# First bias term of an attention step: its wait on the accumulating additions of the last step lowered by one addition

## The chip, the cores and the metric

The kernel runs on one core of a Trainium2 chip. Its engines are TensorE (PE in the profile; its weight loads are PEld), VectorE (DVE), ScalarE (ACT), GpSimd (POOL) and SyncE (SP), which work through instruction streams of their own and wait for one another on semaphores. The metric is the device time of one execution in microseconds (us), the median of a few runs. Three runs of the kernel before gave 3738.53, 3739.90 and 3739.94 us, a median of 3739.9 us.

## The reference

One decoder layer on x of shape 4 x 256 x 128 in float32: causal self-attention, then four layers of cross-attention with feed-forward on a context of 1601 positions, then a mixture of experts, with layer norms after each. Nearly all of the time goes into the cross-attention:

```
def _attention(x, src, dist, bias, Wq, Wk, Wv, Wo, Wth, bth, Wto, bto):
    q = jnp.einsum('bfd,dnh->bfnh', x, Wq) * H ** (-0.5)
    k = jnp.einsum('btd,dnh->btnh', src, Wk)
    v = jnp.einsum('btd,dnh->btnh', src, Wv)
    hbias = jax.nn.relu(dist[..., None] @ Wth + bth)
    qs_bias = (hbias @ Wto + bto)[..., 0]
    logits = jnp.einsum('btnh,bfnh->bnft', k, q)
    logits = logits + bias + qs_bias[:, None]
    w = jax.nn.softmax(logits, axis=-1)
    ...
```

There are 16 heads, 256 queries and 1601 keys, 4 batches and 4 layers. The bias `qs_bias` depends on batch and layer, but not on the head: for each of the 256 x 1601 places it is a sum over 32 hidden units of relu(dist * weight + offset) * weight. The change concerns the making of that sum.

## The kernel before, in words

**Steps, pairs, units.** A step is one batch of one layer; 16 steps, s = 0 to 15, follow each other. A step has 8 pairs of heads (p), each pair 4 units (k), and so 32 units (u = 4p + k): one head and 128 queries each. A unit on TensorE is 12 matmuls of scores (L670), transposes of the probabilities of the unit before (L494), and, in turn, the product with the values (L705, every second unit), the projections of the next pair (L651 the q·k weights, L657 the values, L678), the output projection (L624) and the feed-forward of the step before. The first pair of a step is p = 0.

**What VectorE does in a unit.** It adds the bias to the scores and takes the row minimum in two pieces, of 1200 and 401 keys (`unit_add`, L1240). It adds one bias term of the *next* step for the first 128 queries itself (`bias_term`, L1007, with a relu from ScalarE, L836). It copies or adds whatever TensorE has ready in bank 6 (`copy6`: L1190 the attention outputs, L1197 the residual stream `xcur`). Then it makes the bias term of the next step for the *other* 128 queries (`make_term`, L1012), into one of two buffers, `relu[:, k % 2, BY_DMA]`: units with even u use buffer 0, odd u buffer 1. In every second unit it then copies the q·k weights (`copy_qk`, L1222 and L1224). All this stands in one stream in the order of the code, so what stands behind a waiting `make_term` waits with it.

**Who adds the made terms.** GpSimd issues an accumulating DMA for each (`add`, L448): relu buffer onto `sums[:, parity, BY_DMA]`, in two halves of keys (0 to 799, 800 to 1600) that have a semaphore each, `added[0]` and `added[1]`. Each half waits until the same half of the addition before has landed, so the additions form two chains. A step's sum has 33 additions (`CHAINED`): the mask row first (`maskb`), then u = 0 to 31. The 32 terms of the first sum are made during self-attention (`CHAINED_FIRST`). So the count `16 * (CHAINED_FIRST + s * CHAINED)` says that every addition up to the last of the sum of step s, that of u = 31 made in step s - 1, has landed.

**What waits for the additions.** Two places of the cross-attention on VectorE wait on `added`: the code before `make_term`, which overwrites a buffer (L1313), and the code before `unit_add` of unit 2 in a step, the first to read the half of the sum that the DMAs make, which waits for the full count of that sum (L1281). A term of unit u waits, from u = 2 on, for the addition of unit u - 2, which used the same buffer. On SyncE the load of the mask row for a later step waits on it too, at p = 1.

A step s < 15 begins on VectorE with `unit_add` of u = 0, then `begin_sum` (L1017), `bias_term` (L1007, with the mask as start), then `make_term` of u = 0; the `begun` of `begin_sum` is what GpSimd waits for before it issues the mask's addition. Step 15 makes no terms.

Of the kernel before, what the change touches and what calls it, by code (L numbers as in the profile page):

```python
# [55 lines left out]
def bank6_slots(G):  # L56
    s, p = divmod(G, PAIRS)
    slots = [[], [], [], []]
    if s >= 1 and p in (2, 3):
        slots[0].append(("XN2" if p == 2 else "H1", s - 1))  # L60
        slots[2].append(("H0" if p == 2 else "Y", s - 1))
    if p == 6 and s < STEPS - 1:
        slots[2].append(("XN1", s + 1))
    if s == STEPS - 1 and p >= PAIRS - 2:
        for half in range(2):
            slots[2 * half].append(("XL"[p - PAIRS + 2] + str(half), s))
    if G >= 1:
        slots[1].append(("PVb", G - 1))
        slots[2].append(("O", G - 1))
    slots[3].append(("PVa", G))  # L70
    return slots
# [18 lines left out]
CHAINED = HID + 1  # L90
CHAINED_FIRST = HID
# [32 lines left out]
def build(nc, d):  # L124
    with ExitStack() as ctx:
# [63 lines left out]
        def sems(*names):  # L189
            return [sem(n) for n in names]  # L190

        (made, coef_set, begun, x_back, wo_zero) = sems("made", "coef_set", "begun", "x_back", "wo_zero")
        added = sems("added0", "added1")
# [768 lines left out]
        def _(dve):  # L962
# [9 lines left out]
            def norm_stats(src, width, before):  # L972

                for t in range(width):
                    last = v.bn_stats(bn[:, t, :], src(t))
                link(last)
                apart(dve)
                for t in range(width):
                    last = v.bn_aggr(mv[:, t, :], bn[:, t, :])
                link(last)  # L980
                v.tensor_scalar(vv[:, 0:width], mv[:, 0:width, 1], before, None, ALU.add).then_inc(var_ready, 1)  # L981
# [33 lines left out]
            def begin_sum(n, slot):  # L1015

                v.tensor_scalar(sums[:, n % 2, BY_DMA, :], slot[:, BY_DMA], line[:, at(n)], level[:, at(n)],  # L1017
                                ALU.mult, ALU.add).then_inc(begun, 1)
# [134 lines left out]
            def tokens(ts, x):  # L1153

                ts = list(ts)
                at = slice(ts[0], ts[-1] + 1)
                n = B + NORMS * STEPS - 1 + (0 if ts[0] == 0 else 3)
                half = 0 if ts[0] == 0 else 1
                of_x = lambda i: xs[:, ts[i] // FT, ts[i] % FT, :]
                of_acc = lambda i: acc[:, ts[i], :]  # L1160
                to_x2 = lambda i: x2[:, ts[i], :]
                if x == 0:
                    dve.wait_ge(x_written, B + STEPS - 1 + half)
                    norm_stats(of_x, len(ts), 0.0)
                elif x == 1:
                    norm_rest(n, of_x, len(ts), 1e-6, to_x2, mo_n)
                    dve.wait_ge(mo_n, half + 1)
                elif x == 2:
                    dve.wait_ge(x_back, 16)
                    link(v.tensor_tensor(acc[:, at], x2[:, at], x_sa.rearrange("p (t d) -> p t d", d=D)[:, at], ALU.add))  # L1170
                    norm_stats(of_acc, len(ts), 1e-5)
                else:
                    norm_rest(n + 1, of_acc, len(ts), 0.0, to_x2, mo_x)
                    dve.wait_ge(mo_x, half + 1)
                    link(v.tensor_copy(acc[:, at], x2[:, at]))
# [53 lines left out]
            def unit_add(s, u, k):  # L1229

                n = s * UNITS + u

                if n >= 2:
                    dve.wait_ge(turned, groups_turned(s, u - 1) + 4)
                for c, (lo, hi) in enumerate(((0, CUT), (CUT, T))):
                    dve.wait_ge(scores, 2 * n + (c + 1))
                    if c == 1:
                        dve.wait_ge(scored, 2 * n + 3)
                    apart(dve)
                    v.tensor_tensor_reduce(  # L1240
                        out=chunked(prob[:, k % 2, lo:hi], c),
                        in0=psum[:, 0:3, 0:WIDE] if c == 0 else psum[:, 3, 0:hi - lo],
                        in1=chunked(sums[:, s % 2, k // 2, lo:hi], c), scale=1.0, scalar=BIG if c == 0 else nmA[:, k:k + 1],
                        op0=ALU.add, op1=ALU.min, accum_out=(nmA if c == 0 else nm)[:, k:k + 1]).then_inc(scored, 1)

            def invert_sums(G):

                dve.wait_ge(exped, 4 * (G + 1))
                v.reciprocal(rinv[:], rsum[:, G % 2, :]).then_inc(rinv_done, 1)
# [10 lines left out]
            def end_attention(s):  # L1260
                norm_rest(B + NORMS * s + (2 if s < STEPS - 1 else 3), middle, FT, 1e-6, lambda t: xn[:, t, :], xn_done)
                dve.wait_ge(ffn_ld, 16 * 4 * (s // B + 1))
                link(v.tensor_tensor(xmid[:], xcur[:], bf2[:].rearrange("p (o c) -> p o c", o=1).to_broadcast([P, FT, D]),
                                     ALU.add))

            def pair(s, p, G):
                more = s < STEPS - 1
                slot = dist[:, (s + 1) % 2]
                for k in range(4):
                    u = 4 * p + k  # L1270
                    n = (s + 1) * HID + u
                    tasks6 = bank6_slots(G)[k]
                    for task in tasks6:
                        if task[0] in FIRST:
                            copy6(task)
                    if p == 0:
                        if k == 0:
                            dve.wait_ge(term_done, HID * (s + 1) + 2)
                        elif k == 2:
                            for i in range(2):  # L1280
                                dve.wait_ge(added[i], 16 * (CHAINED_FIRST + s * CHAINED))  # L1281
                    unit_add(s, u, k)
                    if s == STEPS - 1 and p in (4, 5) and k % 2 == 0:
                        tokens(range(DONE), 2 * (p - 4) + k // 2)
                    if k == 1 and G >= 1:
                        invert_sums(G - 1)
                    if p == 0 and k == 0 and more:
                        dve.wait_ge(dist_ld, 16 * (s + 2))
                        begin_sum(s + 1, slot)
                        dve.wait_ge(nmask_done, s + 2)  # L1290
                    if p == 0 and k == 3:
                        if s >= 1:
                            dve.wait_ge(six_copied, SIX["O", G - 1] + 1)
                        norm_stats(middle, FT, 1e-5 if s == 0 else 0.0)
                    elif p == 5 and k == 3 and more:
                        dve.wait_ge(x_written, s + 2)
                        norm_stats(lambda t: xs[:, (s + 1) % B, t, :], FT, 0.0)
                    if more:
                        bias_term(n, k % 2, u == 0, [0], (s + 1) % 2)
                    if p == 1 and k == 1:  # L1300
                        if s >= 1:
                            end_attention(s - 1)
                        else:
                            norm_rest(B, middle, FT, 0.0, lambda t: xs[:, B - 1, t, :], x_written)
                    elif p == 6 and k == 1 and more:
                        norm_rest(B + NORMS * s + 1, lambda t: xs[:, (s + 1) % B, t, :], FT, 1e-6,
                                  lambda t: xn[:, t, :], xn_done)
                    for task in tasks6:
                        if task[0] not in FIRST:
                            copy6(task)  # L1310
                    if more:
                        for i in range(2):
                            dve.wait_ge(added[i], 16 * (CHAINED_FIRST + s * CHAINED + (u if u >= 2 else 0)))  # L1313
                        make_term(n, k % 2, slot)
                    if k == 1 and G < GROUPS - 1:
                        copy_qk(G + 1)
                    if p == LINE_PAIR and k == 3 and more:
                        dve.wait_ge(term_done, n + 3)
                        link(add_line(s + 1, 0, slot))
                    elif p == LINE_PAIR + 1 and k == 3 and s < STEPS - 2:  # L1320
                        negate_mask(s + 2)
                    if p == PAIRS - 1 and k == 2 and more:
                        split_low(s + 1, (s + 1) % 2)
# [128 lines left out]
```

## Time and profile before

| | |
|---|---|
| median of three runs | 3739.9 us |
| profiled execution | 3739.84 us |
| its span, first to last instruction | 3738.0 us |
| busy TensorE matmuls / weight loads | 97% / 90% of the span |
| busy VectorE / ScalarE / GpSimd | 87% / 76% / 27% |
| mean granted TensorE clock | 0.981 of full |

The profile is that of one execution. Between its span and its own time lie 1.84 us. A row of the timeline gives the start of a piece of work in us from the start of the span, its duration, engine, source line, operation, what is written and read, and how many instructions were merged into the row; in brackets at the end stands the idle time of the engine before it and what ended that. Steps 0 to 14 of the cross-attention, those that make terms, take from about 248 to 3412 us of the span.

### The profile page before, as it was taken

To read this page: it belongs to the slowest core of one execution; us is meant where nothing else is said; L and a number is where in the kernel's file an instruction comes from. 1 tells how busy PE (TensorE), PEld (TensorE's weight loads), DVE (VectorE), ACT (ScalarE), POOL (GpSimd) and SP (SyncE) were. 2 spreads that over 40 slices of the span, in tenths; PEclk is the share of its full clock that TensorE was granted. 3 is DMA by queue.
4 is the path that set the end of the run, shared out by engine and by line. 5 is a ranking of instruction groups with operands and counts; after the bars stand their busy time and mean duration, and the time that the engine had idled before them with its cause. 6 is when DMAs were issued, how large, how long until landed. Compare 5 with 4: busy or idle time off the path is not lost. (4 is left out here: it accounts for less than half of the span.)

```text
span 3738.0 us, 80918 instructions
## 1 busy us (share of the span) xinstructions
PE 3618.4 (97%) x32334; PEld 3362.3 (90%) x32334; DVE 3235.8 (87%) x5405; ACT 2842.7 (76%) x4496; POOL 1016.8 (27%) x1129
## 2 busy tenths in 40 slices
PE   5889999999999999999999999999999999999998
PEld 4779999999999999999999999999999999999975
DVE  6889899898898989989888989989889989987547
ACT  4668878788787878787787878878777877877543
POOL 1332222223222323322222222223222232221004
PEclk7789999999999999999999999999999999999999
DMA  7888878878777878888787887878777877874100
GB/s 184 170 165 170 153 146 167 152 153 161 155 150 158 158 152 161 154 157 158 155 151 154 159 153 154 163 152 160 155 151 155 162 153 153 156 131 96 40 14 6
DMA packets 236215, 541.67 MB, mean 145 GB/s; under 512 B 27841, under 2 KB 89793, under 8 KB 235841
## 3 DMA queue, kind: packets, MB, share of 16 engines
q0 software_dynamic: 151776, 432.06, 64.1%
q1 hardware_dynamic: 84064, 104.44, 9.3%
q8 instruction: 258, 4.23, 0.5%
q14 instruction: 117, 0.95, 0.1%
HBM read 99.15 MB, written 5.24 MB: 28 GB/s over the span
## 5 line engine op out<-in xcount | busy, mean ns | idle before, releaser
L448 POOL DMA_DIRECT2D sums<-relu x1024 | 906.7, 933 | 2367.3 <-DVE relu L1012 1558.7
L890 ACT ACTIVATE probT<-banks 128x512 f32<-128x512 f32 (+1 forms) x2048 | 938.5, 515 | 635.5 <-PE banks L494 635.0
L670 PE MATMUL banks<-ctxT,qk_sb 128*128 128x400 f32 (+1 forms) x6144 | 1250.3, 352 | 3.8 <-DVE nmA L1240 3.1
L670 PEld LDWEIGHTS banks<-ctxT,qk_sb 128*128 128x128 f32 x6144 | 1090.8, 189 | 8.3 <-DVE nmA L1240 4.1
L494 PE MATMUL banks<-ident,prob 128*128 128x128 f32 (+1 forms) x6848 | 959.2, 279 | 17.3 <-ACT probT L890 4.6
L1007 DVE SCALAR_TENSOR_TENSOR sums<-relu,slope,sums 128x1601 f32<-128x1601 f32 x497 | 933.2, 1878 | 0.0
L879 ACT ACTIVATE prob<-prob,nm 128x1601 f32<-128x1601 f32 x512 | 840.3, 1641 | 78.5 <-DVE nm L1240 75.7
L494 PEld LDWEIGHTS banks<-ident,prob 128*128 128x128 f32 (+1 forms) x6848 | 788.8, 142 | 117.2 <-issue 46.8
L1240 DVE CUSTOM_DVE_ANT_0 prob<-banks,sums 128x1200 f32<-128x1200 f32 x512 | 719.8, 1406 | 201.0 <-PE banks L670 113.5
L836 ACT ACTIVATE relu<-dist,neg_knot 128x1601 f32<-128x1601 f32 x512 | 840.8, 1643 | 42.7 <-DVE sums L1007 32.1
L705 PE MATMUL banks<-probT,value 128*64 128x128 f32 (+1 forms) x13312 | 783.6, 274 | 17.6 <-DVE xcur L1197 17.4
L705 PEld LDWEIGHTS banks<-probT,value 128*64 128x64 f32 (+1 forms) x13312 | 721.7, 137 | 85.9 <-issue 58.8
L1012 DVE TENSOR_SCALAR relu<-dist,knot,slope 128x1601 f32<-128x1601 f32 x512 | 567.5, 1108 | 52.4 <-DMA sums<-relu 52.2
L657 PE MATMUL banks<-wpair,ctxT_in 128*128 128x128 f32 x3072 | 409.0, 276 | 3.4 <-ACT value L900 0.7
L1240 DVE CUSTOM_DVE_ANT_0 prob<-banks,sums,nmA 128x401 f32<-128x401 f32 x512 | 325.5, 636 | 89.8 <-issue 89.8
L657 PEld LDWEIGHTS banks<-wpair,ctxT_in 128*128 128x128 f32 x3072 | 383.6, 192 | 15.6 <-DVE qk_sb L1224 8.0
L900 ACT ACTIVATE value<-banks 128x512 f32<-128x512 f32 x384 | 231.3, 602 | 2.7 <-PE banks L657 2.7
L1197 DVE SCALAR_TENSOR_TENSOR xcur<-banks,rinv,xcur 128x128 f32<-128x128 f32 x480 | 145.8, 346 | 5.2 <-PE banks L624 0.6
L651 PE MATMUL banks<-xnT,wpair 128*128 128x256 f32 x512 | 132.6, 382 | 0.0
L624 PE MATMUL banks<-wo,outT 128*128 128x256 f32 x512 | 131.8, 380 | 0.4 <-DVE outT L1190 0.4
L440 POOL TENSOR_TENSOR sd<-vv,half 128x2 f32<-128x2 f32 (+2 forms) x41 | 59.9, 1461 | 254.4 <-DVE vv L981 254.4
L879 ACT ACTIVATION_READ_ACCUMULATOR prob<-prob,nm 128x1 f32 x512 | 101.3, 198 | 0.0
(158 smaller groups left out, 1980.9 us busy)
## 6 DMA issues: line engine op xcount, KB each, us to landing
sums<-relu POOLq DMA_DIRECT2D x512, 400.5 KB, 5.6
sums<-relu POOLq DMA_DIRECT2D x512, 400.0 KB, 4.2
dist<-in_fside SPq DMA_DIRECT2D x16, 1601.0 KB, 9.6
wpair<-products SPq DMA_DIRECT2D x128, 128.0 KB, 2.7
maskb<-in_mask SPq DMA_DIRECT2D x16, 800.5 KB, 6.3
ctxT_in<-in_ctxT SPq DMA_DIRECT2D x16, 800.5 KB, 6.0
wpair<-in_wv SPq DMA_DIRECT2D x128, 64.0 KB, 3.4
wo<-in_wo SPq DMA_DIRECT2D x256, 32.0 KB, 3.1
```

What stands on the lines that cost most here:

```text
L448: nc.gpsimd.dma_start(sums[:, parity, BY_DMA, lo:hi], buf[:, lo:hi], accum_op=ALU.add).then_inc(added[i], 16)
L494: return nc.tensor.transpose(out, in_, ident[0:k, 0:k])
L657: last = mat(ps[:, i * P:(i + 1) * P], ctxT_in[:, t * P:(t + 1) * P], wpair[:, at % 2, 2, :], start=True, stop=True)
L670: last = mat(psum[:, 3 * c + i, 0:z - a], qk_sb[:, parity, qp, k % 2, (k // 2) * P:(k // 2 + 1) * P].bitcast(F32R), ctxT[:, s % 2, cp, a:z ...
L705: last = mat(psum[h * HD:(h + 1) * HD, 6, 0:P], value[0:m, at % 2, t, h * HD:(h + 1) * HD], probT[0:m, h, t, :], start=(t == 0), stop=(t = ...
L836: fun(relu[:, buf, tiles], slot[:, tiles], ACT.Relu, bias=neg_knot[:, at(n)]).then_inc(relu_done, 1)
L879: fun(prob[:, k % 2, :], prob[:, k % 2, :], ACT.Exp, scale=-1.0, bias=nm[:, k:k + 1], accum_out=rsum[:, parity, k:k + 1]).then_inc(exped, 1)
L890: last = fun(probT[0:m, (u - 1) % 2, ts[0]:ts[-1] + 1, :], psum[0:m, 4 + g % 2, 0:len(ts) * P].rearrange("p (t q) -> p t q", q=P), ACT.Copy)
L900: fun(value[:, G % 2, ts[0]:ts[-1] + 1, :], psum[:, bank, :].rearrange("p (t q) -> p t q", q=P), ACT.Copy).then_inc(seven_copied, 1)
L1007: last = v.scalar_tensor_tensor(out=sums[:, half, ft, :], in0=relu[:, buf, ft, :], scalar=slope[:, at(n)], in1=start, op0=ALU.mult, op1=AL ...
L1012: v.tensor_scalar(relu[:, buf, BY_DMA, :], slot[:, BY_DMA], knot[:, at(n)], slope[:, at(n)], ALU.max, ALU.mult).then_inc(made, 1)
L1240: v.tensor_tensor_reduce(out=chunked(prob[:, k % 2, lo:hi], c), in0=psum[:, 0:3, 0:WIDE] if c == 0 else psum[:, 3, 0:hi - lo], in1=chunked ...
```

## The change

```
                     if more:
                         for i in range(2):
-                            dve.wait_ge(added[i], 16 * (CHAINED_FIRST + s * CHAINED + (u if u >= 2 else 0)))
+                            dve.wait_ge(added[i], 16 * (CHAINED_FIRST + s * CHAINED + (u if u >= 2 else u - 1)))
                         make_term(n, k % 2, slot)
```

For u = 1 and for u of 2 and more the value is as before. For u = 0 it is lower by 16: the first term of a step waits no longer for the addition of unit 31 of the step before, which reads buffer 1, but for the one of unit 30, which reads buffer 0, the buffer that this term overwrites. Fifteen instructions wait on a lower value, one in each of steps 0 to 14. No instruction is added, taken away or moved on any engine, and the wait of unit 1 still names the addition of unit 31.

## Rows read from the trace of the kernel before

**Rows 1.** The page's busy time: engine, busy us (share), instructions.
```profile
PE 3618.4 (97%) x32334; PEld 3362.3 (90%) x32334; DVE 3235.8 (87%) x5405; ACT 2842.7 (76%) x4496; POOL 1016.8 (27%) x1129
```

**Rows 2.** VectorE's waits from 250 to 3412 us: total us, times, longest.
```profile
DVE relu L1012 <- DMA sums<-relu: 41.8, 22, 3.7
```

**Rows 3.** Timeline of VectorE, two later terms that waited (units 19 of steps 0, 12).
```profile
377.05 1.11 DVE L1012 TENSOR_SCALAR relu<-dist,knot,slope 128x1601 f32<-128x1601 f32 x1 [0.44 <-DMA sums<-relu]
...
2910.79 1.11 DVE L1012 TENSOR_SCALAR relu<-dist,knot,slope 128x1601 f32<-128x1601 f32 x1 [0.22 <-DMA sums<-relu]
```

**Rows 4.** Timeline of VectorE, first pair of step 1.
```profile
459.85 1.88 DVE L1007 SCALAR_TENSOR_TENSOR sums<-relu,slope,maskb 128x1601 f32<-128x1601 f32 x1
464.01 1.11 DVE L1012 TENSOR_SCALAR relu<-dist,knot,slope 128x1601 f32<-128x1601 f32 x1 [2.28 <-DMA sums<-relu]
...
469.25 1.10 DVE L1012 TENSOR_SCALAR relu<-dist,knot,slope 128x1601 f32<-128x1601 f32 x1
...
475.53 1.25 DVE L1197 SCALAR_TENSOR_TENSOR xcur<-banks,rinv,xcur 128x128 f32<-128x128 f32 x4
476.69 1.11 DVE L1012 TENSOR_SCALAR relu<-dist,knot,slope 128x1601 f32<-128x1601 f32 x1
...
484.54 1.41 DVE L1240 CUSTOM_DVE_ANT_0 prob<-banks,sums 128x1200 f32<-128x1200 f32 x1 [0.58 <-issue]
```

**Rows 5.** Timeline of GpSimd, the additions around the same start of step 1.
```profile
461.69 0.86 POOL L448 DMA_DIRECT2D sums<-maskb  x1 [2.91 <-DMA sums<-relu]
464.19 1.06 POOL L448 DMA_DIRECT2D sums<-maskb  x1 [1.65 <-DMA sums<-relu]
...
473.90 0.88 POOL L448 DMA_DIRECT2D sums<-relu  x1 [1.55 <-DMA sums<-relu]
```

**Rows 6.** Timeline of TensorE, first pair of step 1 and first row after.
```profile
454.49 2.44 PE L670 MATMUL banks<-ctxT,qk_sb 128*128 128x400 f32 x12
...
473.19 2.44 PE L670 MATMUL banks<-ctxT,qk_sb 128*128 128x400 f32 x12
476.83 3.06 PE L705 MATMUL banks<-probT,value 128*64 128x128 f32 x52 [1.21 <-DVE xcur L1197]
...
482.11 0.43 PE L670 MATMUL banks<-ctxT,qk_sb 128*128 128x400 f32 x1
```

**Rows 7.** Timeline of TensorE's weight loads, unit 2 of step 1.
```profile
471.73 0.86 PEld L657 LDWEIGHTS banks<-wpair,ctxT_in 128*128 128x128 f32 x7 [0.55 <-DVE qk_sb L1224]
```

**Rows 8.** Timeline of TensorE, first scores of pairs 4 and 5, step 1.
```profile
562.51 2.42 PE L670 MATMUL banks<-ctxT,qk_sb 128*128 128x400 f32 x12
...
588.19 0.60 PE L670 MATMUL banks<-ctxT,qk_sb 128*128 128x400 f32 x2
```

**Rows 9.** TensorE's waits over the whole span: total us, times, longest.
```profile
PE banks L705 <- DVE xcur L1197: 17.4, 15, 1.3
```

**Rows 10.** Timeline of VectorE, terms of units 0 and 2, step 9.
```profile
2154.53 1.11 DVE L1012 TENSOR_SCALAR relu<-dist,knot,slope 128x1601 f32<-128x1601 f32 x1 [3.74 <-DMA sums<-relu]
...
2167.21 1.11 DVE L1012 TENSOR_SCALAR relu<-dist,knot,slope 128x1601 f32<-128x1601 f32 x1
```

**Rows 11.** Timeline of TensorE, first scores of pairs 0 and 1, step 9.
```profile
2143.56 2.44 PE L670 MATMUL banks<-ctxT,qk_sb 128*128 128x400 f32 x12
...
2172.63 0.62 PE L670 MATMUL banks<-ctxT,qk_sb 128*128 128x400 f32 x2
```

**Rows 12.** Timeline of GpSimd, second half of unit 1's addition, step 9.
```profile
2164.35 0.87 POOL L448 DMA_DIRECT2D sums<-relu  x1 [1.63 <-DMA sums<-relu]
```

**Rows 13.** Timeline of VectorE, terms of units 0 and 2, step 0.
```profile
257.85 1.11 DVE L1012 TENSOR_SCALAR relu<-dist,knot,slope 128x1601 f32<-128x1601 f32 x1 [1.71 <-DMA sums<-relu]
...
269.23 1.12 DVE L1012 TENSOR_SCALAR relu<-dist,knot,slope 128x1601 f32<-128x1601 f32 x1
```

**Rows 14.** Timeline of GpSimd, second half of unit 1's addition, step 0.
```profile
269.40 1.06 POOL L448 DMA_DIRECT2D sums<-relu  x1 [3.46 <-DMA sums<-relu]
```

**Rows 15.** Timeline of TensorE, scores of unit 2, step 0.
```profile
260.34 2.97 PE L670 MATMUL banks<-ctxT,qk_sb 128*128 128x400 f32 x10 [1.92 <-DVE nmA L1240]
```

More of the change, by code:

```diff
@@ L1312, in pair @@
                         for i in range(2):
-                            dve.wait_ge(added[i], 16 * (CHAINED_FIRST + s * CHAINED + (u if u >= 2 else 0)))
+                            dve.wait_ge(added[i], 16 * (CHAINED_FIRST + s * CHAINED + (u if u >= 2 else u - 1)))
                         make_term(n, k % 2, slot)
```

## The prediction

> **What bounds the kernel now.** I read the busy times first. TensorE stands at 3618.4 us of matmuls, 97% of the span [rows 1], so it sets the pace, and a wait elsewhere counts only as far as TensorE comes to wait for it. The waits of VectorE come second: `make_term` (L1012) sat idle 22 times for a landing of an accumulating DMA while the steps ran, 41.8 us in all, 3.7 at most [rows 2]. Fifteen of the 22 are the first term of a step. The other seven are terms of units 18 to 21, from 0.44 us in step 0 to 0.22 in step 12 [rows 3], 3.5 us together; the change does not touch them. So the waits that it can touch are 41.8 - 3.5 = 38.3 us, 1.71 of them in step 0 [rows 13] and 36.6 in steps 1 to 14.
>
> The third question is whether TensorE pays for them. In step 1 VectorE is free at 459.85 + 1.88 = 461.73 and starts the term at 464.01, after a wait of 2.28 [rows 4]. TensorE needs 482.11 - 454.49 = 27.62 us from the first scores of this pair of heads to the first of the next [rows 6]. Pairs 4 to 7 have the same kinds of work and take 588.19 - 562.51 = 25.68 [rows 8], so the first pair is 1.94 long. The rows show where: a weight load waits 0.55 for VectorE's copy of the q·k weights [rows 7], and the product with the values waits 1.21 for `xcur`, also VectorE's [rows 6]. That second wait comes 15 times in the whole span, 17.4 us in all [rows 9], about one per step.
>
> Step 9 has the longest wait, 3.74 [rows 10], and its first pair takes 2172.63 - 2143.56 = 29.07 [rows 11], 3.39 too long. So 2.28 of wait goes with 1.94 lost, 3.74 with 3.39: in both the loss is the wait less 0.35. The wait reaches TensorE one for one, past 0.35 us of slack.
>
> **What the change removes.** The term of u = 0 then waits for the addition of u = 30 alone. GpSimd issued both halves of u = 31's addition before it fell idle at 461.69 - 2.91 = 458.78 [rows 5], and it issues a half only when the same half of the addition before has landed; so u = 30 was in by then, and VectorE comes at 461.73. The wait falls to nothing, with 2.9 us to spare. Nothing is added on any engine: the cost side is waits that come nearer.
>
> **What is late next on VectorE.** Unit 1's term waits for u = 31, as before. It starts now at 469.25 [rows 4], would be ready at 469.25 - 2.28 = 466.97, and the second half of u = 31 was in by 464.19, when GpSimd issues the mask's second half on it [rows 5]: 2.8 us clear. Unit 2's term waits for u = 0's addition. It would be ready at 476.69 - 2.28 = 474.41 [rows 4]; that addition was in by 473.90, when the second half of u = 1's goes out [rows 5]. Clear by 0.5, but u = 0's landing does not come earlier by itself, because it hangs on the chain of additions and not on VectorE. In step 9 the same sum gives 2167.21 - 3.74 = 2163.47 [rows 10] against 2164.35 [rows 12]: 0.9 late by the issue. Of the steps after 0 six come out late by the landings, by 0.1 to 0.6 us, step 9 the latest. Step 0 is the bad one: 269.23 - 1.71 = 267.52 [rows 13] against 269.40 [rows 14], so most of its 1.71 returns two units later.
>
> **What TensorE gets.** With VectorE 2.28 earlier in step 1, `xcur` is ready at 475.53 + 1.25 - 2.28 = 474.50 [rows 4]. TensorE wants it at 476.83 - 1.21 = 475.62 [rows 6], and by the 0.55 of the earlier wait [rows 7] sooner, at 475.07. That is 0.6 in hand, so both waits go, and the whole 1.94. The return at unit 2 comes behind `xcur` in VectorE's stream, so it does not bring these waits back; it delays units 3 and 4, where VectorE has 0.58 idle in step 1 [rows 4]. I charge 0.7 us for all of steps 1 to 14, between 0 (all hidden) and 2.4 (the six sums, all paid).
>
> **One effect on the additions.** GpSimd took 1.06 us to issue the mask's second half at 464.19 and 0.86 for the first [rows 5]; the long one ran beside the term of u = 0, 464.01 to 465.12 [rows 4], and ended 0.13 behind it. By the Trainium skill's page "SBUF — State Buffer", section "SBUF: two separate sides", VectorE in a two-port mode and GpSimd exclude each other on a shared port for a whole instruction, so GpSimd cannot write DMA descriptors meanwhile; the trace agrees here by its 0.13. The term now falls on 461.73 to 462.84, beside the issue at 461.69, and leaves the later one free. By the row as it stands that is 0.2 us off the second half, whose landing comes last; by the rule alone the first half would end 0.4 later, at 462.96, and if that half came to decide the landing, up to 0.4 x 15 = 6 us would return. I leave the term out of the sum and keep the 6 us in the range.
>
> **The sum.** Steps 1 to 14: 36.6 - 14 x 0.35 = 31.7. Step 0: TensorE's largest loss there is 1.92 for the row minimum of unit 1 [rows 15], right behind the wait, and it would go; but VectorE is held again at unit 2. Between 0 and 1.71 I take 1.0, nearer the upper end, since TensorE can run ahead of that second wait. Returned at unit 2: 0.7. Together 31.7 + 1.0 - 0.7 = 32.0, and 3739.84 - 32.0 = 3707.8 of the profiled execution's own time. The median of the three runs is 0.06 from that, so it stands for both. The forecast is 3708 us, 3703 to 3713 by itself (0.35 slack gone or doubled: 5 us either way).
>
> **Rivals.**
> - *No change, 3740 us.* The wait would be covered by TensorE's own work. For it speaks that TensorE is busy 97% [rows 1], 119.6 us idle in the whole span. Against it: the length of the first pair follows the wait one for one [rows 4, 6, 10, 11], and 17.4 us of those 119.6 are the 15 waits for `xcur` [rows 9]. The Trainium skill's "Perfetto Trace Analysis", section "Identifying the Most-Contended Engine", says that matmul busy time is no measure of headroom, since matmuls are pipelined; the trace agrees, with 1.94 us lost in a pair that reads as busy. Chance 0.04.
> - *Half comes back at unit 2, about 3722 us.* If the additions of the mask and u = 0 run 1 to 2 us later than now, unit 2's term waits 1.5 or so in most steps; past the 0.58 of idle that is some 0.9 x 15 = 14 us returned. For it: step 0 shows the full return, and landings scatter. Against: 14 steps are late by 0.6 or less. Chance 0.13.
> - *The whole wait comes back, 3701.5 us.* If even the 0.35 is paid somewhere later in the step, all of 38.3 us go. Chance 0.05.
> - *Slower, about 3764 us.* One mechanism: terms and issues collide. A full hold lasts as long as a term plus its tail, 1.11 + 0.13 = 1.24. Four issues in series (mask and u = 0, two halves each) could be held, 5.0 us; u = 0 lands then at 478.9, unit 2's term, ready at 474.41, waits 4.5, which is 2.2 more than the wait removed; less 0.58 idle, 1.6 x 15 = 24 us lost. It decides from the point where u = 0 lands 2.8 us later than now (0.5 in hand and 2.28). Against it: terms of two units lie 5.2 us apart [rows 4], so one series cannot be hit four times. Chance 0.02.
>
> **How the numbers follow.** The forecast's own chance is 0.76. Under 0.2% (7.5 us) a measurement of this kernel can't tell from no change. Faster by more than that: 0.76 + 0.13 + 0.05 = 0.94; within it 0.04; slower 0.02. The range that should hold the time 8 times in 10 reaches from 3702, near the whole wait, to 3719, which takes in the 6 us of held issues and a part of the second rival.
>
> **What the profile after would show.** The first term of a step without idle time before it, and VectorE's total for L1012 near 41.8 - 38.3 = 3.5 us plus what appears at unit 2 (1 to 5 us, step 0 foremost). The row of TensorE waiting for `xcur` 15 times gone. First pairs of steps 1 to 14 at 25.7 to 26.2 us. Wrong would be: waits of over 1 us at unit 2 in most steps; first pairs still 27 long though VectorE does not wait (then `begin_sum` and the norm statistics in that pair are the load, and not the wait); or other pairs of the step growing by what the first gives back.

## The result, and the profile after

The changed kernel took 3714.1 us in the median of four runs (3707.05 to 3716.38), the kernel before 3739.9 beside it. The ratio is 0.9929, with an interval of 0.9911 to 0.9946: 20 to 33 us faster, 25.8 by the medians. The forecast was 3708 us, between 3702 and 3719.

The profiled execution took 3716.2 us, its span 3714.4. Busy times have hardly moved against [rows 1]; what has gone is idle time. The page's busy times after:

```profile
PE 3612.8 (97%) x32334; PEld 3366.4 (91%) x32334; DVE 3236.5 (87%) x5405; ACT 2843.2 (77%) x4496; POOL 1040.1 (28%) x1129
```

The waits after, VectorE's and TensorE's, answer to [rows 2] and [rows 9] (total us, times, longest):

```profile
DVE relu L1012 <- DMA sums<-relu: 11.9, 17, 2.3
...
PE banks L705 <- DVE xcur L1197: 2.8, 3, 1.2
```

So 41.8 us became 11.9, and 17.4 became 2.8. None of the 17 is a first term of a step: eight are terms of unit 2 (3.1 us), seven of units 18 to 21 (4.7), and two, which the forecast did not have, are terms of unit 5 (2.33 in step 4, 1.84 in step 7).

The first pair of step 1 on VectorE after, to lay beside [rows 4] (timeline rows, as there):

```profile
461.70 1.88 DVE L1007 SCALAR_TENSOR_TENSOR sums<-relu,slope,maskb 128x1601 f32<-128x1601 f32 x1
463.49 1.11 DVE L1012 TENSOR_SCALAR relu<-dist,knot,slope 128x1601 f32<-128x1601 f32 x1
...
475.17 1.24 DVE L1197 SCALAR_TENSOR_TENSOR xcur<-banks,rinv,xcur 128x128 f32<-128x128 f32 x4
476.33 1.11 DVE L1012 TENSOR_SCALAR relu<-dist,knot,slope 128x1601 f32<-128x1601 f32 x1
...
484.44 1.41 DVE L1240 CUSTOM_DVE_ANT_0 prob<-banks,sums 128x1200 f32<-128x1200 f32 x1 [0.84 <-issue]
```

The term follows `bias_term` without a gap (461.70 to 463.49, where [rows 4] have 459.85 to 464.01), and from there to `xcur` 11.68 us pass, as before (11.52). TensorE in the same pair, beside [rows 6] and [rows 8]:

```profile
456.34 2.44 PE L670 MATMUL banks<-ctxT,qk_sb 128*128 128x400 f32 x12
...
474.38 2.43 PE L670 MATMUL banks<-ctxT,qk_sb 128*128 128x400 f32 x12
476.75 3.06 PE L705 MATMUL banks<-probT,value 128*64 128x128 f32 x52
...
482.02 2.42 PE L670 MATMUL banks<-ctxT,qk_sb 128*128 128x400 f32 x12
```

The product with the values has no wait before it, and the pair takes 482.02 - 456.34 = 25.68 us, to the hundredth what [rows 8] give for a later pair. The first pairs of steps 1 to 14 take 25.70 in the mean. Step 9, which had 29.07 [rows 11], is now like the others:

```profile
2132.34 2.44 PE L670 MATMUL banks<-ctxT,qk_sb 128*128 128x400 f32 x12
...
2158.02 1.16 PE L670 MATMUL banks<-ctxT,qk_sb 128*128 128x400 f32 x5
```

From step 1 on a step lasts 208.9 to 209.0 us from first scores to first scores where it lasted 210.8 to 212.2, with two exceptions: step 4 takes 211.37 and step 7 takes 210.71, those with the wait at unit 5. Set out by stages, from the first scores of steps 0 and 15 in the profiled executions:

| us | before | after | after, second profile (experiment 1) |
|---|---|---|---|
| span's start to step 0 | 247.8 | 251.2 | 246.2 |
| steps 0 to 14 | 3163.0 | 3135.0 | 3130.4 |
| step 15 and the rest | 327.3 | 328.2 | 327.6 |
| span | 3738.0 | 3714.4 | 3704.1 |

Against the forecast's sum, which took 32.0 us off the steps, the first profile after has 28.0 in the steps, 4.0 less, and a start 3.4 us later, in code that the change does not touch; against its own second profile the steps lack 4.6.

### The profile page after: what moved, and what is told of

Its sections match the earlier page's. It is cut to its first block, busy times and chain, and to the rows that moved or that the text cites. A ratio compares the mean times of both kernels' runs of the same rounds, so it can differ in the third digit from the quotient of the medians.

```text
span 3714.4 us, 80918 instructions
## 1 busy us (share of the span) xinstructions
PE 3612.8 (97%) x32334; PEld 3366.4 (91%) x32334; DVE 3236.5 (87%) x5405; ACT 2843.2 (77%) x4496; POOL 1040.1 (28%) x1129
## 4 chain that ended last, share of the span: by engine, by line
PE 43%; ACT 7%; issue 1%; DVE 0%; POOL 0%; POOLq 0%; ACTq 0%; DVEq 0%
PE banks L670 14%; PE banks L705 11%; PE banks L494 10%; ACT probT L890 3%; PE banks L657 3%; ACT prob L879 2%; ACT relu L836 2%; PE banks L624 2%; PE banks L651 2%; PE banks L759 1%; ACT value L900 1%; PE banks L629 0%; PE banks L636 0%; PE banks L678 0%; DVE dist L989 0%
## 5 line engine op out<-in xcount | busy, mean ns | idle before, releaser
L448 POOL DMA_DIRECT2D sums<-relu x1024 | 918.9, 941 | 2321.5 <-DVE relu L1012 1408.2
L440 POOL TENSOR_TENSOR sd<-vv,half 128x2 f32<-128x2 f32 (+2 forms) x41 | 70.2, 1713 | 254.5 <-DVE vv L981 254.5
```

Of the source, the lines that this page charges most:

```text
L448: nc.gpsimd.dma_start(sums[:, parity, BY_DMA, lo:hi], buf[:, lo:hi], accum_op=ALU.add).then_inc(added[i], 16)
```

## Experiments

**1. The changed kernel again, five runs.** No edit. The question was what moves between executions of one program.

> The changed kernel once more, unaltered, for a second profile and five more times. In the first profile the steps got 28 us shorter, but the self-attention ahead of them ended 3.4 us later, with TensorE's granted clock at 0.50 between 240 and 250 us (0.79 before). Theory (the waits): first pairs of steps 1 to 14 take 25.7 us again, steps are 27 to 33 us shorter together, and the spread of the times (3707 to 3716) goes with the mean granted clock: near 0.984 the time is about 3707, near 0.981 about 3716. Rival (landings): the spread comes from terms of units 2 and 5 that wait by chance for an addition, 2 us each, with the clock the same in all runs.

Measured: 3710.9 us (3705.94 to 3712.47), before beside it 3740.5, ratio 0.992 (0.9906 to 0.9933). VectorE's waits for landings in the steps:

```profile
DVE relu L1012 <- DMA sums<-relu: 3.4, 7, 0.7
```

No wait at unit 5, every step from 1 on 208.9 to 209.0 us long, and 3163.0 - 3130.4 = 32.6 us gained in the steps. The start lies 5.0 us earlier than in the first profile after. TensorE's granted clock just ahead of it differs (windows of before, of after and of this run; columns: us, TensorE busy (instructions), granted clock, DMA share, GB/s):

```profile
240.00:250.00 10.00, 8.74 (x52) 0.79 1.03 212
```

```profile
240.00:250.00 10.00, 9.45 (x43) 0.50 1.00 201
```

```profile
240.00:250.00 10.00, 7.75 (x55) 1.00 0.97 208
```

The clock is at the lower level, 1.2 GHz, for all of this window in after, at 2.4 GHz for all of it here, and in before it changes within. With the lower level go more busy time and fewer matmuls. The two executions of one program differ here, so the change is not what does it. It is not the whole of the 5.0 us: matched one by one, VectorE's terms of self-attention are already 2.4 us apart at 238 us, and 2.6 arise in this window. Whether the clock alone makes them was not isolated: over the five runs a higher mean clock does not order the times (three runs at 0.983 spread from 3705.9 to 3711.8).

**2. The changed wait in steps 0 to 7 alone.**

```
- ... (u if u >= 2 else u - 1)
+ ... (u if u >= 2 else u - 1 if s < 8 else 0)
```

> The change in steps 0 to 7 alone; steps 8 to 14 keep the old wait. Theory (each step's wait costs that step): first pairs of steps 1 to 7 take 25.7 us, those of steps 8 to 14 27.6 to 29 us, as in the kernel before; the gain is that of the first eight steps, 16.0 us of steps 1 to 7 and 1 to 1.5 of step 0, so about 3723 us, 3719 to 3729 with the clock's spread. Rival (the gain is no matter of the single steps, but of where the whole run falls against loads or the clock): first pairs are alike in all steps, or the time is near 3710 or near 3740.

Measured: 3723.6 us (3718.56 to 3728.66), ratio 0.9953 (0.994 to 0.9967). Steps 1 to 7 take 208.9 to 209.1 us, steps 8 to 14 210.8 to 212.0. TensorE's first scores of pairs 0 and 1, steps 7 and 8:

```profile
1707.00 2.44 PE L670 MATMUL banks<-ctxT,qk_sb 128*128 128x400 f32 x12
...
1732.68 0.60 PE L670 MATMUL banks<-ctxT,qk_sb 128*128 128x400 f32 x2
...
1915.88 2.42 PE L670 MATMUL banks<-ctxT,qk_sb 128*128 128x400 f32 x12
...
1943.49 0.80 PE L670 MATMUL banks<-ctxT,qk_sb 128*128 128x400 f32 x3
```

25.68 where the wait is lowered, 27.61 where it is not. The seven steps 8 to 14 have 17.67 us of waits at unit 0 and are 15.16 longer than seven of 208.95: the loss is the wait less 0.36 a step. What one half of the steps gains stays in them and is neither lent to nor taken from the other. Step 0 took 206.18 us where experiment 1 has 204.91; its term of unit 5 waited for half an addition issued beside the mask row's load, a wait that experiment 4 takes up (GpSimd, SyncE's queue, VectorE):

```profile
278.53 1.24 POOL L448 DMA_DIRECT2D sums<-relu  x1 [2.69 <-DMA sums<-relu]
278.66 0.33 SPq L365 DMA_DIRECT2D maskb<-in_mask  x1
...
285.87 1.11 DVE L1012 TENSOR_SCALAR relu<-dist,knot,slope 128x1601 f32<-128x1601 f32 x1 [1.10 <-DMA sums<-relu]
```

**3. A wait for one addition more than before.** Unit 0 waits for the mask's addition as well, which changes nothing in the order of the work.

```
- ... (u if u >= 2 else u - 1)
+ ... (u if u >= 2 else 1 - u)
```

> The wait of the first term made longer instead of shorter: it waits for the mask row's addition of the new sum, one addition later than in the kernel before. In step 1 of the profile before the mask row's second half landed about 5 us after that of unit 31 (the next half went out at 469.33, against 464.19), so the wait of 2.28 us becomes about 7.4. Theory (past 0.35 us of slack TensorE loses the wait one for one): 14 steps lose about 5 us more each, 70 to 75 us, so about 3813 us (3795 to 3830), and first pairs take 32 to 33 us. Rival (TensorE has other work ready for part of it, and the near one-for-one slope holds for short waits only): first pairs under 30.5 us, the time under 3780.

Measured: 3814.7 us beside 3741.7, ratio 1.0193 (1.0178 to 1.0208). VectorE's wait, and TensorE in the first pair of step 1:

```profile
DVE relu L1012 <- DMA sums<-maskb: 110.9, 15, 8.6
```

```profile
463.01 2.44 PE L670 MATMUL banks<-ctxT,qk_sb 128*128 128x400 f32 x12
...
480.45 4.37 PE L670 MATMUL banks<-ctxT,qk_sb 128*128 128x400 f32 x12 [4.50 <-DVE nmA L1240]
...
496.06 2.44 PE L670 MATMUL banks<-ctxT,qk_sb 128*128 128x400 f32 x12
```

The waits rose by 110.9 - 38.3 = 72.6 us over before and the time by 73.0. In steps 1 to 14 the wait is 7.51 in the mean and the first pair 32.87, 7.19 over the 25.68 that pairs 4 and 5 take: wait less 0.32. That is the forecast's rule at three times the dose, and the pair of step 1 (33.05) shows where it then bites first, at the row minima of the scores.

One rival comes with this edit: behind the long idle time TensorE's granted clock is partly at the lower level in step 1, 0.70 in this window, where before has 1.00 over the whole first pair:

```profile
480.45:488.00 7.55, 7.55 (x38) 0.70 0.90 162
```

The trace of step 1 speaks against it as the price. VectorE leaves the wait 7.80 us later than in the same pair of experiment 1, is 7.65 late at unit 2's scores and 7.38 from unit 4 on, and waits for no scores of TensorE in between. So VectorE sets the time there, and the slack is idle time of its own: that ahead of unit 2's scores and of unit 4's, which shrinks (0.84 at unit 4 in after, 0.58 here).

**4. The mask row's load one pair later.** After the first result one question was open: what makes unit 5 wait in some steps? Two things meet there. The load of the mask row (L365, 800 KB over SyncE's queue) starts at p = 1, and GpSimd issues the second half of unit 3's addition beside VectorE's term of unit 4. Step 4 of the first profile after, GpSimd, SyncE's queue and VectorE in order of time:

```profile
1111.46 0.86 POOL L448 DMA_DIRECT2D sums<-relu  x1 [0.52 <-DMA sums<-relu]
1114.59 1.64 POOL L448 DMA_DIRECT2D sums<-relu  x1 [2.26 <-DMA sums<-relu]
1115.03 1.11 DVE L1012 TENSOR_SCALAR relu<-dist,knot,slope 128x1601 f32<-128x1601 f32 x1
1115.15 1.81 POOL L440 TENSOR_TENSOR sd<-vv,half 128x2 f32<-128x2 f32 x1
1115.45 0.42 SPq L365 DMA_DIRECT2D maskb<-in_mask  x1
...
1124.15 1.11 DVE L1012 TENSOR_SCALAR relu<-dist,knot,slope 128x1601 f32<-128x1601 f32 x1 [2.33 <-DMA sums<-relu]
1124.35 1.04 POOL L448 DMA_DIRECT2D sums<-relu  x1 [6.19 <-DMA sums<-relu]
```

The issue at 1114.59 takes 1.64 instead of 0.86 and ends at 1116.23, 0.09 behind the term and 0.78 after the load's issue began. The next issue on the same half of keys, which needs its landing, comes at 1124.35, 9.76 later, and VectorE has waited 2.33 by then. In the second profile after (experiment 1) the same step shows the other case:

```profile
1108.39 0.86 POOL L448 DMA_DIRECT2D sums<-relu  x1 [1.44 <-DMA sums<-relu]
1110.06 1.15 SPq L365 DMA_DIRECT2D maskb<-in_mask  x1
1113.59 0.86 POOL L448 DMA_DIRECT2D sums<-relu  x1 [1.46 <-DMA sums<-relu]
```

Not held, the issue is over 0.8 before the load comes, and the next follows 5.20 after it. Either the hold or the load, or only both, could make the 9.76; or the square root (L440) between them. So the load was moved and all else left:

```
-                elif p == 1 and s < STEPS - 2:
+                elif p == 2 and s < STEPS - 2:
```

> The changed kernel with the load of a later step's mask row (800 KB) issued one pair of heads later, p = 2 instead of p = 1. In the profile after, the second half of unit 3's addition took 9.5 and 9.0 us to land in steps 4 and 7, beside that load, and the term of unit 5 waited 2.33 and 1.84 us for it. Theory (the load holds up the addition): no wait of over 1 us at unit 5 in any step; additions of units 8 and 9 become the slow ones, with VectorE idle enough there; the time falls by 0 to 4 us against the changed kernel at the same granted clock, about 3707 to 3712. Rival (GpSimd's square root of the norm, which stands between the same additions, is what delays them): the waits at unit 5 stay, 2 us in one to three steps, and the time is that of the changed kernel.

Measured: 3708.7 us (3708.28 to 3709.64, four runs), ratio 0.9914 (0.99 to 0.9927). No wait at unit 5 and no long step. In its step 4 the issue is held all the same, with the root beside it:

```profile
1111.29 1.60 POOL L448 DMA_DIRECT2D sums<-relu  x1 [2.08 <-DMA sums<-relu]
1111.85 1.77 POOL L440 TENSOR_TENSOR sd<-vv,half 128x2 f32<-128x2 f32 x1
1116.65 0.86 POOL L448 DMA_DIRECT2D sums<-relu  x1 [1.84 <-DMA sums<-relu]
```

The next issue follows 5.36 later, and in step 9, held as well (1.62), 5.77. Hold and root are there and cost nothing; without the load beside it the addition is in time. That unit 5 does not wait in this one profile would show little by itself, since experiment 1 has no such wait either.

**5. Three buffers instead of two.** A term then waits for the addition of three units back.

```
+ relu_c = sb("relu_c", [P, T])
+ made_in = lambda n: (relu[:, 0, BY_DMA], relu[:, 1, BY_DMA], relu_c[:, :])[n % 2 if n < HID else (n - HID + 2) % 3]
...
- ... (u if u >= 2 else u - 1)
+ ... (u - 1 if u >= 3 else u - 2)
```

> The changed kernel with three buffers in turn for the terms that the DMAs add, so that a term waits for the addition of the term three before it, from the first step on. Theory (what is left of the waits is hidden but for unit 5): VectorE's idle time before these terms in the steps falls from 11.5 us to under 1 us, first pairs stay at 25.7 us, and the time gains only what the waits at unit 5 cost, 0 to 5 us: 3705 to 3712. Rival (the waits that moved to unit 2, 0.3 to 0.9 us in nine steps, and those of units 18 to 21 cost TensorE too): 8 us or more, 3705 or below at the same granted clock.

Measured: 3707.5 us (3705.9 to 3709.27), ratio 0.991 (0.9897 to 0.9924). The terms by buffer (count | busy us, mean ns | idle before):

```profile
L1014 DVE TENSOR_SCALAR relu<-dist,knot,slope 128x1601 f32<-128x1601 f32 x352 | 389.7, 1107 | 10.8 <-DMA sums<-relu 10.7
L1014 DVE TENSOR_SCALAR relu_c<-dist,knot,slope 128x1601 f32<-128x1601 f32 x160 | 177.5, 1109 | 0.0
```

The 10.7 us are in self-attention; from 250 us on no term waits for a landing. Yet steps 0 to 14 take 3130.1 us, 0.3 less than in experiment 1 with its 3.4 us of waits. So the waits at units 2 and 18 to 21 cost nothing that can be seen there (experiment 7 has an exception).

This trace also parts the hold from the load. In step 10 unit 3's second half goes out late, behind a late landing, and is not held (SyncE's queue, GpSimd):

```profile
2363.59 0.50 SPq L367 DMA_DIRECT2D maskb<-in_mask  x1
2364.21 0.86 POOL L450 DMA_DIRECT2D sums<-relu  x1 [3.38 <-DMA sums<-relu]
...
2372.63 0.86 POOL L450 DMA_DIRECT2D sums<-relu_c  x1 [5.75 <-DMA sums<-relu]
```

It ends 1.48 behind the beginning of the load, and the next of its half follows 8.42 after it; step 0 here and in experiment 8 show the same (7.70 and 8.52). So the load stretches an addition that is not held. With three buffers no term waits for it.

**6. One load more at the same place.** A second load of 800 KB into a buffer that nothing reads, just ahead of the mask row's.

```
+ if s > 0:
+     sp.wait_ge(extra_ld, 16 * s)
+ sp.dma_start(extra[:], d["mask"][s % B].to_broadcast([P, T])).then_inc(extra_ld, 16)
```

> The changed kernel with a second load of 800 KB at p = 1 of each step, ahead of the mask row's load and from the same array, into a buffer that nothing reads. Moving the load (the run with p = 2) showed no wait at unit 5, but the unmoved kernel's second profile shows none either, so that run tells nothing. Theory (the load holds up the addition that is under way beside it): with twice the load an addition of unit 3 or 4 lands some 3 to 6 us later, the term of unit 5 or 6 waits 1 to 4 us in most steps, and the time rises by 10 to 45 us against the changed kernel, to 3720 to 3755. Rival (GpSimd's norm root between the issues, or chance in the landings, delays the addition): waits at units 5 and 6 in none to three steps, the time within 4 us of the changed kernel's 3711.

Measured: 3714.1 us (3711.58 to 3714.6), ratio 0.9926 (0.9909 to 0.9942). Unit 5 waits once, in step 11 (GpSimd, SyncE's queue, VectorE):

```profile
2574.08 1.47 POOL L454 DMA_DIRECT2D sums<-relu  x1 [2.22 <-DMA sums<-relu]
2575.15 0.35 SPq L369 DMA_DIRECT2D extra<-in_mask  x1
2575.54 0.43 SPq L370 DMA_DIRECT2D maskb<-in_mask  x1
...
2584.19 1.11 DVE L1018 TENSOR_SCALAR relu<-dist,knot,slope 128x1601 f32<-128x1601 f32 x1 [3.04 <-DMA sums<-relu]
```

That step takes 211.91 us and all others from step 1 on 208.9 to 209.2, although terms of units 6 and 7 now wait eight times, 5.9 us in all. The expected size failed: the loss was 3 us against the 3711 expected of the changed kernel, not 10 or more, and none against the single run beside it (3714.4, experiment 7). That time is the one its rival named, but the mechanism of the theory is there: the first halves of unit 4's additions, issued behind the loads and not held, take 9.5 to 11.4 us to land, 6.6 to 9.1 with one load (experiment 1), and those of unit 5 4.0 to 5.6 in both. The long ones are waited for at units 6 and 7, where VectorE has time to spare: steps 7 and 9, with two or three such waits each, are 0.3 us longer than in experiment 1 (209.18). Only the wait at unit 5 cost a step more.

**7. The changed kernel, a third and a fourth profile.** No edit; the fourth ran beside experiment 8 on the same chip.

> The changed kernel a third time, for one more profile: how often a term of unit 5 waits. Theory (a chance of order: it waits only where unit 3's second half goes out beside or behind the mask row's load): waits of 1 to 2.5 us at unit 5 in none to three steps, each making its step about 2 us longer than the 209.0 of the others; all other steps at 208.9 to 209.0 us whatever the waits at units 2 and 18 to 21. Rival (the steps differ by something else): steps of over 210 us without such a wait, or such a wait in a step of 209.

> The changed kernel, five more times beside the next one. Theory (chance collisions of unit 3's addition with the mask row's load, 2 to 3.5 us each, none to two in a run, plus the clock ahead of the steps): 3706 to 3716, median 3709 to 3713.

Measured: 3714.4 us in a single run, and 3711.6 in five runs (3710.87 to 3719.48), ratio 0.993 (0.9917 to 0.9944). The third profile has two waits at unit 5 (2.29 in step 4, 2.81 in step 9, steps of 211.33 and 212.62 us), the fourth one (2.40, a step of 211.37). Step 9 of the third:

```profile
2159.23 0.49 SPq L365 DMA_DIRECT2D maskb<-in_mask  x1
2159.73 1.47 POOL L448 DMA_DIRECT2D sums<-relu  x1 [1.04 <-DMA sums<-relu]
...
2169.70 1.04 POOL L448 DMA_DIRECT2D sums<-relu  x1 [5.24 <-DMA sums<-relu]
```

That step is 3.74 longer than in experiment 1, more than its wait at unit 5: a wait of 1.41 at unit 2, 1.00 more than in experiment 1, had left VectorE 0.94 late when unit 5's began. So a wait at unit 2 is not free where one at unit 5 follows.

In all five cases of the four profiles the issue was held (1.47 to 1.65 us) and ended 0.5 to 2.0 us after the load's began. Issues that were over when the load came landed in 4.75 to 7.4 us. In the kernel before, the latest such issue was over 1.2 us ahead of the load, and unit 5 never waited.

**8. Three buffers again, beside the changed kernel.** The kernel of experiment 5.

> The kernel with three buffers again, five more times beside the changed kernel. Theory (three buffers cover the collisions, and nothing else is left of the waits): 2 to 4 us below the changed kernel of the same call, 3705 to 3710, and a smaller spread; every step of its profile at 208.9 to 209.1 us. Rival (the difference of 3.3 us in the first comparison was the clock's): medians within 1 us.

Measured: 3707.0 us (3706.51 to 3707.33, four runs), ratio 0.9912 (0.9899 to 0.9926); the changed kernel beside it 3711.6. The intervals of the two ratios overlap, but all four runs lie below all five of the changed kernel. It has the lowest median of the versions tried, 4.6 us below the changed kernel; its times spread by 0.8 us here and by 3.4 in experiment 5.

## Why the prediction was right, and where it was off

*TensorE pays the wait less 0.35.* Held, at three doses: experiment 2 gives 0.36 for 2.5 us of wait, experiment 3 gives 0.32 for 7.5, and with the wait gone the first pair takes 25.70 us, the length of pairs 4, 5 and 7. Not all pairs are alike, as the prediction had it of 4 to 7: pair 6 takes 25.9 us before and after, pairs 1 to 3 25.9 to 27.2. The slack is idle time of VectorE and not of TensorE, by step 1 of experiment 3.

*The wait falls to nothing.* Held: no first term of a step waits in any profile of the changed kernel.

*The rows of `xcur` go.* In the first pairs, yes: what is left in experiment 1 is 0.4 us once, behind the steps. The first profile has that one too (2.8 us in all) and 1.2 us each in steps 4 and 7, those with the long landing. TensorE behind the wait in step 4, first held for the q·k weights and then for `xcur`, the pattern of [rows 6, 7] one pair later:

```profile
1126.65 1.16 PE L657 MATMUL banks<-wpair,ctxT_in 128*128 128x128 f32 x8 [0.76 <-DVE qk_sb L1224]
...
1131.75 3.06 PE L705 MATMUL banks<-probT,value 128*64 128x128 f32 x52 [1.21 <-DVE xcur L1197]
```

*Back at unit 2, 0.7 us plus most of step 0.* The waits came, 2.4 to 3.4 us over the step terms of unit 2 (1 to 5 forecast), but cost at most the 0.3 to 0.6 us that three buffers gain in the steps, where no wait at unit 5 follows. Step 0 gave 1.5 to 1.8 us (206.69 to 204.9 to 205.2) where 1.0 was set down.

*The sum.* Where unit 5 does not wait, steps 0 to 14 give 32.6 us; the sum had 32.0. The mechanism and its size were right, and the rivals fall. No change and slower are out by the ratio. Half back at unit 2 is out because three buffers take those waits away and gain next to nothing. The whole wait is out because the first pairs are now as short as pairs 4, 5 and 7 and have nothing more to give, and the steps gained 32.6 and not 38.3.

*The step that failed* is the list of what is late next. It looked at units 1 and 2 and set nothing down for unit 5. The waits there sum to 0, 2.4, 4.2 and 5.1 us in the four profiles, and the steps with them are 0, 2.3, 4.2 and 6.0 us longer than the same steps of experiment 1. They are paid in full, without the slack of unit 0. The copy of the q·k weights stands in the code behind the term of the second unit of each pair (once a pair, not in every second unit), so it is late with unit 5's term. The waits came where the issue of unit 3's second half ended behind the beginning of the mask row's load. That the load is needed, experiment 4 shows with two held issues that cost nothing; that it stretches an addition issued behind it without any hold, experiment 5 and the additions of unit 4 in experiment 6 show. What the hold does is to push the issue behind the load: in the four profiles every case was held. The forecast did see that terms would now fall beside other issues. It looked at the mask's halves at a step's start, where a hold cost nothing: in step 4 of the first profile after, the term stands beside such an issue:

```profile
1090.38 1.11 DVE L1012 TENSOR_SCALAR relu<-dist,knot,slope 128x1601 f32<-128x1601 f32 x1
...
1090.41 1.20 POOL L448 DMA_DIRECT2D sums<-maskb  x1 [2.95 <-DMA sums<-relu]
```

The issue ends at 1091.61, 0.12 behind the term. The Trainium skill's "SBUF — State Buffer", section "SBUF: two separate sides", has GpSimd unable to write DMA descriptors while a two-port operation of VectorE runs; by this 0.12, and the 0.09 of unit 3's issue, the trace agrees with it. The issues of additions that take over 1.3 us rose from 19 in before to 27 to 33 in the profiles after, of 1054. The 6 us kept in the range for holds was of the right size, though the loss arises at unit 5 and through the load. That the first median, 3714.1, lies outside the forecast's own 3703 to 3713 and inside the range is in part luck: the room was made for another mechanism, and in the profiled execution the later start took part of it. The later medians are 3710.9 and 3711.6.

The first profiled execution after lies 8.4 us over the sum's 3707.8: 4.0 of them in the steps, 3.4 in their later start and 1.0 behind them. The start lies between 246.2 and 251.2 us in the four profiles, at 247.8 in before; the program is the same in all four, and the forecast gave no room to that by name.

*Not settled:* why the load stretches an addition issued behind it by more than one issued just before. That landings are slow because the two share the DMA queues' time was not isolated. Nor was what decides the granted clock in self-attention.

## What to carry to other kernels

Where a stage repeats, take its period from the first to the last instruction of one kind, and subtract a like stage without the wait: that gave 1.94 and 3.39 us, and the rule "wait less slack" held up to three times the dose. When a wait goes, everything behind it moves earlier against the streams that do not move: go along the whole stage, not only to the next two waits, and ask at each load and each GpSimd issue what now falls together. A buffer more costs memory; here it took out every such wait in the steps.

## What was not expected of the hardware

Half an addition whose issue on GpSimd was held until an 800 KB load over SyncE's queue had begun took 9.3 to 10.3 us until the next of its chain could go (the first profile after, experiments 6, 7 and 8); issued behind the load with little or no hold, 7.5 to 8.5 (experiments 2, 5 and 8); and 5.2 and 5.4 in the two rows of experiment 4 where no load had begun by then, once not held and once held. The hold itself is short, some 0.6 to 0.8 us over the usual 0.86; by these cases its price is that it can push the end of the issue behind the start of the load.

The granted clock of TensorE in the 10 us ahead of the steps was 0.50 in one execution and 1.00 in another of the same program, and the steps began 5.0 us apart. A difference of a few us between two kernels is therefore read from the stage that was changed, and not from the span.
